# Masking the exponentials on VectorE in five of eight slots, four norms applied on ScalarE, all engines reordered

### What does this kernel compute?

```python
# x (16, 512, 128) float32, adj (16, 512, 512) int32
def _layernorm(x, axis=-1, eps=1e-05):
    m = jnp.mean(x, axis=axis, keepdims=True)
    v = jnp.var(x, axis=axis, keepdims=True)
    return (x - m) / jnp.sqrt(v + eps)

# layer 0: attention, 8 heads of 16, then a feed-forward block with two norms of its own
allowed = (adj > 0) | (jnp.swapaxes(adj, 1, 2) > 0) | eye
scores = jnp.einsum('bhqd,bhkd->bhqk', q * scale, k)
scores = jnp.where(allowed[:, None], scores, -jnp.inf)
attn = jax.nn.softmax(scores, axis=-1)
ctx = jnp.einsum('bhqk,bhkd->bhqd', attn, v)
...
x = _layernorm(x + L0(x, adj))   # attention and feed-forward
x = _layernorm(x + L1(x, adj))   # attention over edges, one head
x = _layernorm(x + L2(x, adj))   # sum over four relations
x = _layernorm(x + L3(x, adj))   # two convolutions with elu
```

### What does the change do?

Five of the eight slots (1, 3, 4, 5 and 7) no longer get the mask matmul; their unmasked tiles are exponentiated, and VectorE then takes the minimum of the exponential and (mask + 2^100), for four heads in one instruction. The product with the values waits for that. Four of the six norms of a graph are applied by ScalarE as scale times x plus offset; VectorE negates the means and GpSimd makes the offsets. The lists of all engines are new; the last products of a graph move to the step behind it. In the prologue the first heads are loaded in two halves, the later weights after the first shift, and the folding of weights comes later and uses other banks. FILL adds dummy matmuls of 256 columns ahead of pieces of the first three graphs; BUSY and WARM_UP have other counts.

```diff
-NEVER = -1e30
+NEVER = -2.0 ** 100
...
-BUSY = {('late', 'turn_h1', 0, 14): 12, ('mid', 'gat_turn', 0, 15): 5, ('late', 'agg', 0, 15): 27, ('late', 'turn_y3', 0, 15): 18, ('late', 'turn_h1', 0, 15): 9}
-WARM_UP = (6, 14, 10)
+BUSY = {('late', 'turn_h1', 0, 14): 13, ('mid', 'gat_turn', 0, 15): 5, ('late', 'agg', 0, 15): 31, ('late', 'turn_y3', 0, 15): 22, ('late', 'turn_h1', 0, 15): 9}
+FILL = {
+    ('next', 'proj', 0, 1): 2, ('attn', 'S', 5, 0): 2, ('attn', 'S', 6, 0): 2, ('next', 'proj', 1, 1): 2,
...
+}
+WARM_UP = (9, 8, 6, 14)
...
+MASKED = (1, 3, 4, 5, 7)
+SCALAR_NORMS = {'mid': (2, 3), 'late': (0, 1)}
...
 PE_ORDER = order("""
-    attn.S.0 attn.S.1 attn.S.2 late.agg.0 late.agg.1 mid.turn_ctx.0 attn.S.3 late.agg.2 late.agg.3 mid.turn_back.0
...
+    attn.V.5@1 attn.S.0 attn.S.1 attn.S.2 attn.V.6@1 mid.V.7 attn.S.3 late.agg.0 late.agg.1 attn.S.4 attn.S.5
...
+            def fill_in(count):
+                steady = w("ident").bitcast(BF16)
+                for _ in range(count):
+                    nc.tensor.matmul(B[1][:, 0:2 * P], steady[:, 0:P], steady, start=True, stop=True)
...
-                    nc.tensor.matmul(bank_of(g, "T", n)[:, :], k_pack[:, h, kt * P:(kt + 1) * P], q_pack[:, h, :],
-                                     start=True, stop=False)
-                    nc.tensor.matmul(bank_of(g, "T", n)[:, :], ident16[:, :], barred[p][:, kt, :], start=False,
-                                     stop=True).then_inc(shifted, 1)
+                    if slot in MASKED:
+                        nc.tensor.matmul(bank_of(g, "T", n)[:, :], k_pack[:, h, kt * P:(kt + 1) * P], q_pack[:, h, :],
+                                         start=True, stop=True).then_inc(shifted, 1)
+                    else:
+                        nc.tensor.matmul(bank_of(g, "T", n)[:, :], k_pack[:, h, kt * P:(kt + 1) * P], q_pack[:, h, :],
+                                         start=True, stop=False)
+                        nc.tensor.matmul(bank_of(g, "T", n)[:, :], ident16[:, :], barred[p][:, kt, :], start=False,
+                                         stop=True).then_inc(shifted, 1)
...
-                    pe.wait_ge(exped, g * SCORE_TILES + GROUP * (n + 1))
+                    if n in MASKED:
+                        pe.wait_ge(masked, g * len(MASKED) + (MASKED.index(n) + 1))
+                    else:
+                        pe.wait_ge(exped, g * SCORE_TILES + GROUP * (n + 1))
...
+                if what == "apply":
+                    src, dst = SOURCE[role], RESULT[role][n]
...
+                    for t in range(TILES):
+                        last = nc.scalar.activation(dst[:, t, :], src[:, t, :], ACT.Identity,
+                                                    bias=offset[role][:, t:t + 1], scale=rstd[role][:, t:t + 1])
+                    last.then_inc(normed[role], 1)
...
+                if what == "mask":
+                    kt = n % TILES
+                    dve.wait_ge(exped, g * SCORE_TILES + GROUP * (n + 1))
+                    nc.vector.scalar_tensor_tensor(
+                        probs[n % 4][:, :, :], barred[p][:, kt:kt + 1, :].broadcast_to((P, GROUP, NODES)), -NEVER,
+                        probs[n % 4][:, :, :], ALU.add, ALU.min).then_inc(masked, 1)
...
+                    if k in SCALAR_NORMS[role]:
+                        alone(dve, moments_ready[role], g * per + (k + 1))
+                        nc.vector.tensor_scalar(minus_mean[role][:, :].rearrange("p (t o) -> p t o", o=1),
+                                                moments[role][:, :, 0:1], -1.0, None, ALU.mult
+                                                ).then_inc(mean_negated[role], 1)
```

More of the change, by code:

```diff
@@ L110 @@
[L110 to L114, removed]
@@ new lines @@
+    attn.S.13 late.rel.2 mid.turn_z.0 attn.S.14 attn.S.15 late.rel.3 mid.ff1.0 mid.ff1.1 attn.M.0 mid.ff1.2 mid.ff1.3
+    attn.S.16 attn.S.17 next.proj.2 mid.ff2.0 mid.ff2.1 mid.ff2.2 mid.ff2.3 attn.T.0 attn.T.1 attn.S.18 late.turn_y3.0
+    late.near1.0 attn.S.19 late.near1.1 attn.T.2 attn.S.20 attn.S.21 late.root.0 late.near_w.0 attn.T.3 attn.T.4
+    attn.T.5 attn.S.22 attn.V.0 attn.T.6 attn.S.23 attn.T.7 attn.S.24 late.turn_h1.0 attn.S.25 attn.T.8 attn.T.9
+    late.near2.0 mid.turn_y1.0 attn.S.26 attn.T.10 attn.S.27 mid.gat_right.0 mid.gat_h.0 attn.T.11 attn.S.28 attn.T.12
@@ L118 @@
+    mid.gat_h.1 attn.S.29 late.near2.1 late.near2.2 late.root.1 attn.S.30 attn.S.31 attn.T.13 late.near_w.1 attn.T.14
+    attn.M.1 attn.T.15 attn.V.1 attn.V.2 mid.gat_turn.0 mid.gat_turn.1 attn.T.16 attn.T.17 attn.T.18 mid.gat_turn.2
+    mid.gat_turn.3 attn.T.19 attn.T.20 attn.V.3 mid.gat_sum.0 attn.T.21 attn.T.22 mid.gat_sum.1 attn.T.23
+    mid.gat_sum.2 attn.T.24 attn.T.25 mid.gat_sum.3 attn.T.26 attn.T.27 attn.T.28 attn.T.29 attn.T.30 attn.T.31
+    attn.V.4
 """)
 PE_RAMP = order("""
-    attn.S.0@0 attn.S.1@0 attn.S.2@0 attn.S.3@0 attn.S.4@0 attn.S.5@0 attn.S.6@0 next.proj.0@1 attn.S.7@0 attn.S.8@0
@@ L141 @@
[L141 to L145, removed]
@@ L151 @@
[L151 to L154, removed]
+    attn.S.0@0 attn.S.1@0 attn.S.2@0 next.proj.0@1 attn.S.3@0 attn.S.4@0 attn.S.5@0 attn.S.6@0 next.proj.1@1
+    attn.S.7@0 attn.S.8@0 attn.S.9@0 attn.S.10@0 attn.S.11@0 attn.S.12@0 attn.S.13@0 attn.S.14@0 attn.S.15@0
@@ new lines @@
+    attn.T.17@1 attn.T.18@1 mid.gat_turn.2@0 mid.gat_turn.3@0 attn.T.19@1 attn.T.20@1 attn.V.3@1 attn.T.21@1
+    attn.T.22@1 mid.gat_sum.0@0 attn.T.23@1 mid.gat_sum.1@0 mid.gat_sum.2@0 attn.T.24@1 attn.T.25@1 mid.gat_sum.3@0
+    attn.T.26@1 attn.T.27@1 attn.T.28@1 attn.T.29@1 attn.T.30@1 attn.T.31@1 attn.V.4@1 attn.V.5@1 attn.V.6@1
+    attn.S.0@2 attn.S.1@2 attn.S.2@2 mid.V.7@1 attn.S.3@2 late.agg.0@0 late.agg.1@0 attn.S.4@2 attn.S.5@2
+    next.proj.0@3 attn.S.6@2 attn.S.7@2 mid.turn_ctx.0@1 late.agg.2@0 late.agg.3@0 attn.S.8@2 attn.S.9@2
@@ new lines @@
+    mid.turn_back.0@1 attn.S.10@2 late.rel.0@0 attn.S.11@2 mid.wo.0@1 late.agg.4@0 late.agg.5@0 attn.S.12@2
+    late.rel.1@0 late.rel.2@0 late.agg.6@0 late.agg.7@0 attn.S.13@2 attn.S.14@2 attn.S.15@2 mid.turn_z.0@1
+    late.rel.3@0 next.proj.1@3 attn.S.16@2 mid.ff1.0@1 mid.ff1.1@1 attn.M.0@2 mid.ff1.2@1 mid.ff1.3@1 attn.S.17@2
+    next.proj.2@3 mid.ff2.0@1 mid.ff2.1@1 mid.ff2.2@1 mid.ff2.3@1 attn.T.0@2 attn.S.18@2 late.turn_y3.0@0 attn.S.19@2
+    attn.T.1@2 late.near1.0@0 late.near1.1@0 attn.S.20@2 attn.T.2@2 attn.S.21@2 late.root.0@0 late.near_w.0@0
@@ L164 @@
[L164 to L167, removed]
-    attn.V.1@15 attn.V.2@15 attn.T.14@15 attn.T.15@15 attn.T.16@15 mid.gat_turn.0@14 mid.gat_turn.1@14 attn.T.17@15
@@ L182 @@
+    mid.gat_sum.3@15 late.agg.0@15 late.agg.1@15 late.agg.2@15 late.agg.3@15 late.rel.0@15 late.agg.4@15 late.agg.5@15
+    late.rel.1@15 late.agg.6@15 late.agg.7@15 late.rel.2@15 late.rel.3@15 late.turn_y3.0@15 late.near1.0@15
+    late.near1.1@15 late.root.0@15 late.near_w.0@15 late.turn_h1.0@15 late.near2.0@15 late.near2.1@15 late.near2.2@15
+    late.root.1@15 late.near_w.1@15
 """)
@@ L206 @@
-    attn.T.22@1 attn.T.23@1 attn.T.24@1 attn.T.25@1 attn.T.26@1 attn.T.27@1 attn.T.28@1 attn.T.29@1 attn.T.30@1
-    attn.T.31@1 mid.high.0@0 mid.C.1@1 late.agg.0@0 late.agg.1@0 mid.back.0@1 late.agg.2@0 late.agg.3@0
+    attn.T.31@0 mid.C.1@0 next.proj.0@2 mid.back.0@0 next.proj.1@2 mid.z.0@0 mid.ff1.0@0 mid.ff1.1@0 next.proj.2@2
+    mid.ff1.2@0 mid.ff1.3@0 attn.M.0@1 attn.T.0@1 attn.T.1@1 attn.T.2@1 attn.T.3@1 attn.T.4@1 attn.T.5@1 attn.T.6@1
+    attn.T.7@1 attn.T.8@1 mid.apply.2@0 attn.T.9@1 attn.T.10@1 mid.y1.0@0 attn.T.11@1 attn.T.12@1 mid.h.0@0
@@ new lines @@
+    attn.T.13@1 mid.h.1@0 mid.leaky.0@0 mid.leaky.1@0 mid.leaky.2@0 mid.gat_top.0@0 mid.leaky.3@0 mid.gat_exp.0@0
+    mid.gat_exp.1@0 attn.M.1@1 mid.gat_exp.2@0 mid.gat_exp.3@0 attn.T.14@1 attn.T.15@1 mid.gat_turn.0@0
+    mid.gat_turn.1@0 attn.T.16@1 attn.T.17@1 attn.T.18@1 attn.T.19@1 mid.gat_turn.2@0 mid.gat_turn.3@0 attn.T.20@1
+    attn.T.21@1 attn.T.22@1 attn.T.23@1 attn.T.24@1 attn.T.25@1 attn.C.0@1 attn.T.26@1 attn.T.27@1 attn.T.28@1
+    attn.T.29@1 attn.T.30@1 attn.T.31@1 mid.apply.3@0 mid.high.0@0 mid.C.1@1 late.agg.0@0 next.proj.0@3 late.agg.1@0
@@ L208 @@
+    mid.back.0@1 late.agg.2@0 late.agg.3@0
 """)
 ACT_DRAIN = order("""
-    next.proj.0@15 mid.z.0@13 next.proj.1@15 mid.ff1.0@13 mid.ff1.1@13 mid.ff1.2@13 mid.ff1.3@13 attn.M.0@14
-    late.degree.0@12 late.high.0@12 next.proj.2@15 attn.T.0@14 attn.T.1@14 late.y3.0@12 late.near.0@12 attn.T.2@14
-    attn.T.3@14 attn.T.4@14 attn.T.5@14 late.elu.0@12 attn.T.6@14 late.part.0@12 late.h1.0@12 attn.T.7@14 attn.T.8@14
-    attn.T.9@14 mid.y1.0@13 late.part.1@12 attn.T.10@14 mid.h.0@13 attn.T.11@14 mid.h.1@13 mid.leaky.0@13
@@ L234 @@
-    late.degree.0@15 late.high.0@15 late.y3.0@15 late.near.0@15 late.elu.0@15 late.part.0@15 late.part.1@15
-    late.h1.0@15 late.near.1@15 late.elu.1@15
+    next.proj.1@15 mid.z.0@13 mid.ff1.0@13 mid.ff1.1@13 mid.ff1.2@13 attn.M.0@14 mid.ff1.3@13 late.apply.0@12
```

(93 more changed lines are left out.)

325 lines of the change are left out of this document (144 added, 181 removed), and 10 rows, old and new, of the table FILL.

### What did one profiled run look like?

One profiled execution on the slowest core, in us unless ns is written; L12 is line 12 of the kernel. 1 busy time (PEld: TensorE's weight loads), 2 busy tenths in 40 slices (PEclk: granted clock), 3 DMA queues, 4 the chain that ended last, 5 costly groups with the idle time before them and its releaser, 6 DMA issues. The chain is left out here.

```text
span 1228.6 us, 20450 instructions
## 1 busy us (share of the span) xinstructions
PE 1185.6 (96%) x6891; PEld 733.9 (60%) x6891; DVE 920.1 (75%) x3019; ACT 700.8 (57%) x1413; POOL 290.6 (24%) x346
## 2 busy tenths in 40 slices
PE   6999999999999999999999999999999999999885
PEld 2445565666666576656656566665657666666553
DVE  3667496878869697886969788796978789695554
ACT  1245557474746748474665847375574747467432
POOL 3012130314122040413214031322303132222310
PEclk7599999999999999999999999999999999999998
DMA  7650413324060522415051341505143250300000
GB/s 177 149 138 9 106 42 97 77 63 94 18 155 18 121 53 70 89 45 126 18 130 44 80 93 36 120 19 134 39 101 72 65 134 9 79 1 10 1 9 9
DMA packets 30632, 87.58 MB, mean 71 GB/s; under 512 B 5056, under 2 KB 5568, under 8 KB 26304
## 3 DMA queue, kind: packets, MB, share of 16 engines
q1 hardware_dynamic: 25824, 68.97, 20.7%
q0 software_dynamic: 4608, 16.78, 8.1%
q10 hardware_dynamic: 96, 0.52, 0.2%
HBM read 77.60 MB, written 25.17 MB: 84 GB/s over the span
## 5 line engine op out<-in xcount | busy, mean ns | idle before, releaser
L1103 DVE CUSTOM_DVE_ANT_0 ring<-ring,barred 128x512 f32<-128x512 f32 x512 | 345.7, 704 | 37.3 <-PE ring L704 27.4
L938 ACT ACTIVATE probs<-ring 128x512 f32<-128x512 f32 x512 | 278.9, 597 | 122.9 <-PE ring L724 120.8
L704 PE MATMUL ring<-k_pack,q_pack 65*128 65x512 f32 x512 | 253.4, 543 | 8.0 <-DMA k_pack<-bounce_k 4.1
L722 PE MATMUL ring<-q_pack,k_pack 66*128 66x512 f32 x512 | 241.9, 512 | 2.5 <-DMA q_pack<-shift 2.0
L724 PE MATMUL ring<-barred,ident 128*128 128x512 bf16 x512 | 202.4, 395 | 0.0
L1316 POOL TENSOR_TENSOR spread_mid<-moments_mid,eps_tile 128x4 f32<-128x4 f32 x64 | 18.2, 285 | 610.0 <-DVE moments_mid L1121 610.0
L704 PEld LDWEIGHTS ring<-k_pack,q_pack 65*128 65x128 f32 x512 | 98.7, 198 | 70.3 <-DVE maxima L1103 24.9
L739 PE MATMUL C_bank<-probs,values 128*32 128x512 f32 x1024 | 123.1, 598 | 0.0
L722 PEld LDWEIGHTS ring<-q_pack,k_pack 66*128 66x128 f32 x512 | 100.0, 195 | 29.2 <-ACT probs L938 12.0
L724 PEld LDWEIGHTS ring<-barred,ident 128*128 128x128 bf16 x512 | 50.2, 98 | 107.3 <-issue 94.8
L1009 ACT ACTIVATE agg_T<-B_bank 128x512 f32<-128x512 f32 x64 | 38.2, 596 | 127.7 <-PE B_bank L830 127.7
(11 more groups left out here) (153 smaller groups left out, 2078.6 us busy)
## 6 DMA issues: line engine op xcount, KB each, us to landing
q_pack<-bounce_q SPq DMA_DIRECT2D x64, 256.0 KB, 4.2
k_pack<-bounce_k SPq DMA_DIRECT2D x62, 256.0 KB, 5.6
codes<-adj POOLq DMA_DIRECT2D x16, 512.0 KB, 5.4
codesT<-adjT POOLq DMA_DIRECT2D x16, 512.0 KB, 5.3
bounce_k<-k_hi SPq DMA_DIRECT2D x16, 512.0 KB, 3.8
x_turned<-xT SPq DMA_DIRECT2D x16, 256.0 KB, 3.1
bounce_q<-q_hi SPq DMA_DIRECT2D x16, 256.0 KB, 2.3
bounce_q<-q_lo SPq DMA_DIRECT2D x16, 256.0 KB, 2.3
```

The costliest lines, as they stand in the source:

```text
L704: nc.tensor.matmul(bank_of(g, "S", n)[:, :], q_pack[0:ONE_ROW + 1, h, t * P:(t + 1) * P], k_pack[0:ONE_ROW + 1, h, :], start=True, stop=Tr ...
L722: nc.tensor.matmul(bank_of(g, "T", n)[:, :], k_pack[:, h, kt * P:(kt + 1) * P], q_pack[:, h, :], start=True, stop=False)
L938: nc.scalar.activation(probs[slot % 4][:, j, :], bank_of(g, "T", n)[:, :], ACT.Exp, scale=SCALE).then_inc(exped, 1)
L1103: nc.vector.tensor_tensor_reduce(out=bank, in0=bank, in1=barred[p][:, n % TILES, :], scale=1.0, scalar=-3e38, op0=ALU.add, op1=ALU.max, ac ...
```

### How long did it take before?

| what | before |
|---|---|
| time, median of 3 executions (lowest, highest) | 1235.68 us (1233.19, 1238.24) |
| the profiled execution's time, and its span | 1230.45 us, 1228.6 us |
| TensorE busy, instructions | 1185.6 us (96%), 6891 |
| VectorE busy, instructions | 920.1 us (75%), 3019 |
| ScalarE busy, instructions | 700.8 us (57%), 1413 |
| GpSimd busy, instructions | 290.6 us (24%), 346 |
| mask matmuls, line 724 | 512 records of 395 ns mean |
| exponentials, line 938 | 512 of 597 ns mean |
| copies of the context, line 944, two per graph, between 200 and 520 us | 9, the first starts at 214.0 us and the last at 495.8 us |

### What was expected?

TensorE was taken to bound the kernel: 1235.7 us, less 69 for removed mask matmuls, plus 11 for late score tiles, less 6 at the start, gives 1171 us, range 1148 to 1203 us.

### Faster or slower?

The kernel now needs 0.55% more time.

The changed kernel took 1243.1 us (median of 8 executions, 1241.2 to 1249.3), the kernel before 1239.0 us (8 executions, 1230.4 to 1241.5). The ratio is 1.0055, 95% interval 1.0031 to 1.008: slower by half a per cent, where 1171 us had been forecast. The profiled execution took 1243.16 us, its span is 1240.3 us.

A forecast was written before the change was run, and what follows sets the result against it.

The forecast's parts named there:

- 20 matmuls at 0.217 us per graph: Steady stretch, TensorE: mask matmuls removed from five slots in eight save 4.3 us per graph, 69 us over 16 graphs.
- the 66.1 forecast: Time of one graph in the steady stretch after the mask matmuls leave TensorE: from 70.45 to 66.1 us.
- The masking's price on VectorE: Five maskings of 128x2048 per graph at 2.2 us each, 11 us per graph; VectorE rises to about 62 us.
- The 11 us set aside for it: TensorE waiting for score tiles that a nearly full VectorE reads late: 0.7 us per graph, 11 us in all.
- The sum: Whole kernel: 1235.7 - 69 + 11 - 6 = 1171 us.
- ScalarE's load: ScalarE's work per graph goes from 43 to about 48 us and stays clear.
- The start: 6 us forecast: Between 40 and 120 us, fillers and earlier loads return some 6 us of low clock and idle TensorE.
- The rival in the prediction: Masking of 4.5 us: VectorE needs 74 us per graph, ending near 1290 us; chance of slower by over 0.5% 0.06.

### Why was the prediction wrong?

The forecast was 1171 us with a chance of 0.91 for faster; the kernel became 0.55% slower. The main cause has two halves. The 320 removed mask matmuls were worth much less than the 69 us they were priced at: left out of the kernel before, with nothing in their place, they gave 18 us. And the change brought a wait that ate most of what they gave: VectorE's masking holds up a small GpSimd product, which TensorE waits for near the start of each step. With that product replaced by a fill, and nothing else changed, the time fell from 1243.1 to 1220.4 us.

**The step that failed first: 20 matmuls at 0.217 us per graph, 69 us in all, "lies on the path, because TensorE is the path".** The spacing of 0.22 us was found again in the changed kernel, but TensorE being busy 199.5 of 200 us did not mean that a step would be shorter by what it no longer does. With those matmuls left out of the kernel before and nothing added, it took 1217.4 us, 1.45% or 18 us less. VectorE and ScalarE work in lists of fixed order, and three banks pass between them and TensorE; when TensorE is done sooner, it arrives at banks that are still being read (its weight loads waited 37.1 us for row maxima and 32.3 us for exponentials, 24.9 and 12.0 us before). The busy share hides this: in that kernel TensorE still counts as busy 197.6 of 200 us, though a step takes 68.9 us in place of the 66.1 forecast. A record lasts 0.38 us where the next can start after 0.22, so waits of up to some 0.16 us leave no gap between records (an estimate from these two numbers).

In 12 steps at full clock 52 us were forecast from these matmuls, and 18 came. Halving the exponentials of those slots brought 11 us more, halving all of them no more than that. The other 23 us stay unexplained. With all exponentials halved, the longest list of waits for a bank is for the row maxima that VectorE takes (38.3 us, 105 weight loads); no run shortened those. At the start the missing matmuls even cost time: the granted clock was 0.63 and 0.80 between 40 and 120 us, where the kernel before had 0.78 and 0.91, and the fourth graph came 6 us later. In the new order, whose start ran at 0.91 and 1.00, the same matmuls, put back, cost 39 us.

**The masking's price on VectorE: right in length, wrong in effect.** One masking took 2282 ns (2.2 us forecast), and VectorE's share came to 90% (181 of 200 us; 94% forecast). The 11 us set aside for it were to come from score tiles read late. What it cost was 22 us, shown by cutting the maskings to 8 elements (1220.8 us), and it came by another way: with the maskings whole and GpSimd's offset written by a fill that reads nothing, the time was the same, 1220.4 us. The sum had no term for that offset, a product of two 128x4 tiles. While a masking runs, a reading instruction of GpSimd that begins after it is held until it ends: the product took 1.77 us in place of 0.20, in the norm that the relation matmuls wait for, and TensorE's matmuls waited 22.2 us there, once per graph.

The page SBUF — State Buffer of the Trainium skill, section "Who interferes with whom", states the rule: a VectorE instruction with two SBUF inputs contends with a GpSimd instruction that reads SBUF, and not with one that only writes. The traces agree: 1.77 us for the product and 0.10 us for the fill at the same place.

**The four norms moved to ScalarE.** ScalarE's load was nearly foreseen. The prediction left out that a norm is also a chain. Four applies take 1.65 us on ScalarE where four of VectorE took 1.12, and the offset comes on top. In the drain, where no masking runs beside it, the same norm of the last graph shows this alone, first in the kernel before, then in the changed one (the chain of waits: start, us, what):

```profile
1201.25 0.39 DVE moments_late L1121 x4
...
1201.99 1.03 POOL rstd_late L1321
...
1203.05 1.12 DVE y L1126 x4
...
1204.86 0.70 DVE part_lo L1206
...
1211.25 0.39 DVE moments_late L1208 x4
...
1212.00 1.01 POOL rstd_late L1413
...
1213.32 1.65 ACT y L1021 x4
...
1215.66 0.70 DVE part_lo L1298
```

From the moments to the low halves it is 3.6 us before and 4.4 us after. In the steady steps, the norm that the relation matmuls wait for took 3.6 to 4.5 us before and 6.0 us after; with the offset filled it took 4.3 us.

**The start: 6 us forecast, 3.4 us found in the traces, and the end gave it back.** TensorE's first transpose of maxima of the fourth graph starts at 236.55 us before and at 233.11 us after, while the granted clock between 40 and 120 us rose from 0.78 and 0.91 to 0.91 and 1.00. From the same point of the last graph to the end it takes 147 us before (1081.73 to 1228.6) and 153 us after (1087.42 to 1240.3), 6 us longer; with the offset filled it is still 151.7 us, so most of that is not the held product. In between, 12 steps take 845.2 us before and 854.3 us after, where the forecast wanted some 800. The traced execution of the kernel before is one of its fastest (1230.45 us, with a median of 1239.0), so at the start the gain over a usual one may be larger than 3.4 us.

**The sum.** The 12 steps, each read from one traced execution, leave out the start and the end, where the clock differs. The kernel before took 1239.0 us beside the changed kernel, and 1234.0 to 1236.0 us beside the other six:

| kernel | median us | 12 steps, us |
|---|---|---|
| before | 1239.0 | 845.2 |
| before, without the mask matmul in five slots | 1217.4 | 826.9 |
| the same, exponentials of the five slots halved | 1206.3 | 816.0 |
| the same, all exponentials halved | 1203.2 | 815.9 |
| changed | 1243.1 | 854.3 |
| changed, mask matmuls put back | 1282.0 | 880.4 |
| changed, maskings of 8 elements | 1220.8 | 835.4 |
| changed, offset by a fill | 1220.4 | 834.2 |

With the matmuls put back, the 12 steps take 35 us more than before: that is what the rest of the change costs there. The held product is 20 us of it; the other 15 us (applies on ScalarE, the wait between exponential and product, the new orders) were not taken apart. The removed matmuls give 26 us where 52 were forecast, which leaves the 9 us that the change costs. The rival in the prediction, a masking of 4.5 us that fills VectorE, did not happen either: the way to a slower kernel went through an engine that is 27% busy.

### What carries over to other kernels?

An instruction of the busiest engine is worth its spacing only as far as the next waits leave room. Leave the work out, with nothing in its place, and time that first: one run shows what the order of the kernel lets through. It is no ceiling, since another order may let through more (26 us against 18 us in the same 12 steps here), and the granted clock of its start has to be compared too. When long VectorE instructions with two operands in SBUF are added, look at what GpSimd reads at that time and who waits for it, however small its instructions are. A norm that moves to another engine is judged as a chain (statistics, scale, offset, apply), not by its busy time.
